# A megakernel of linear attention and a routed and shared feed-forward net: bounds read one expert ahead, the mean square placed in front of the dealing, the last stage's sums spread anew

## The chip, the cores and the metric

One core of one Trainium2 chip. The metric is the device time of one launch in microseconds; before the change three runs took 705.03, 705.13 and 709.88 us, so the median is 705.13 us.

## The reference

The input x is 4 sequences of 1024 tokens of width 256, 4096 tokens in all. All weights are float32.

```python
xn = layernorm(x)
# attention: 16 heads of 16, linear, no softmax
q, k = relu(xn @ Wq) / 4, relu(xn @ Wk) / 4
v, u = xn @ Wv, silu(xn @ Wu)
kv = einsum('bhlk,bhlv->bhkv', k, v)
o = einsum('bhlk,bhkv->bhlv', q, kv)
s = (o / rms(o) * u) @ Wo             # rms over the 16 of a head
# feed-forward on xn: 4 of 16 experts (width 176) for each token, and a shared one (width 704)
w, ids = top_k(softmax(xn @ gate_w.T), 4)
routed = sum over the 4 chosen e: w_e * (silu(xn @ g_e) * (xn @ u_e)) @ w2_e.T
shared = sigmoid(xn @ sgate_w.T) * (silu(xn @ g) * (xn @ u)) @ down.T
out = x + s * silu(shared + routed)
```

## The kernel before, in words

Products are made with split operands: a float32 value is taken as high + low in the float32r type (`w_hi`, `w_lo`), and each product is three matmuls (high by high, high by low, low by high). For each operand ScalarE (ACT) casts the high part out of PSUM and VectorE (DVE) subtracts to get the low part. So nearly all of TensorE's (PE's) work is released by the pair ACT, then DVE. The order on each engine is written out by hand, in one block per stage for each engine; semaphores tie them. At the border between two blocks all engines meet.

**Stage 1, `attention` (0 to 225 us).** 16 units of 256 tokens, in 4 blocks b of 4 units (a block is one sequence). For each unit n DVE takes `statistics(n)` and, for several units at once, the reciprocal square root by a chain of small steps (`inverse`, which calls `rsqrt_steps` with 11 links, each waiting for the one before), then `normalise(n)`. PE turns the unit (`transpose_x`, L777), ACT casts `xs_hi` (`high_x`, L382), DVE makes `xs_lo` (`low_x`, L560), and PE does `keys_values` (L793, into psKV), `gates` (L815 to L817, into psUG), `queries` (L793, into psQ) and `key_value_sums` (L839). The attention's output of block b - 1 is made during block b: `outputs(i)` for pairs i of tiles into psQ (L875), ACT's `square(i)` (L404), DVE's `mean_square(i)` (L609 sums the squares, L612 multiplies by the gate and so frees psQ), `inverse_norms`, `normed` (L623), PE's `turn` (L891), ACT's `turned` (L410), PE's `head_out` (L903) and ACT's `head_out` (L414). Because `queries` and `outputs` share the bank psQ, `queries(n + 2)` of a block waits until `mean_square(i + 3)` is done. Routing: `choose(b)`, PE's `ranks(b)` (L850 to L858), and DVE's `deal(b)` (L593 to L604), which gives the rows of 32 indirect DMAs by which GpSimd (POOL) scatters the block's tokens to their experts' places in HBM (L372). After block 3 DVE builds the tables `first` (the first tile of each expert) and `tile_row` (`tile_tables`), the semaphore `tables` says so, and the first unit of the shared expert runs beside the last block's output. The queue of SyncE (SP) loads tile 0 of the experts when all scatters have landed (L1216).

**Stage 2, `routed_experts` (225 to 514 us).** The tokens lie sorted by expert, in 71 tiles of 256 tokens; where an expert's tiles begin is known only at run time. Each engine runs, for each expert e, `expert_tiles`: its first tile, then a loop over g from `bounds[e] + 1` to `bounds[e + 1]`. The bounds are registers, read by `value_load` from `first` in SBUF (`bound`, L1264): three at the start of the stage, then the one for e + 3 behind expert e's first tile (on PE inside of it). For each tile PE does `up` (L1102), the transposes of the next tile in the middle of it (L1433), and `down` of the tile before (L1116); ACT and DVE split, gate and store (L1362, L1404, L1123 to L1158). SP loads the tiles into a ring of 4 (`load_tile` L1216 for tiles 1 to 3, each waiting for the one before to land, then `refill` L1290) and stores the results (L1298). POOL loads the experts' weights and splits them. Before the first tile PE runs filler matmuls, `keep_pace` (L1460), 12 ahead of the first transposes and 8 behind.

**Stage 3, `shared_and_finish` (514 to 705 us).** Two things run beside each other. The shared expert works on 7 chunks of 512 tokens in 6 steps each, 42 steps q: PE `up(q)` (L1704) and `down(q - 1)` (L1713), ACT `silu(q)` (L1598) and `high(q)` (L1605), DVE `hidden(q)` (L1625, in a sixth step L1627) and `low(q)` (L1632, in a sixth step L1634). In a sixth step, the next step's first product waits for `hidden`. The finish works on 16 tiles m of 256 tokens: POOL gathers the 4 experts' rows of each (8 indirect DMAs, L1569, a ring of 5 tiles), ACT begins the sum (`begin`, L1590), DVE adds six times (`add`, L1643), adds the shared part (`total`, L1658), ACT gates (`gated`, L1582), DVE multiplies and adds x (`product` L1664, `result` L1672), SP stores (L1553). `BEGIN[m]` is the step at which tile m begins; in each step every engine first does the shared expert's part and then what is due of the tiles.

## Time and profile before

| | us |
|---|---|
| median of the three runs | 705.13 |
| the profiled execution | 706.6 |
| its span in the trace | 704.9 |
| PE busy | 654.3 (93%) |
| DVE busy | 505.5 (72%) |
| POOL busy | 378.8 (54%) |
| ACT busy | 344.7 (49%) |
| mean granted clock of PE, share of full speed | 0.977 |

All instructions and waits of one execution are timed. The page gives each engine's busy time, the waits say who was waited for, the timeline lists instructions in order, and the windows give busy time by stretch. A line number is that of the kernel before, printed above. A matmul's duration overlaps with the next one's, so the distance from start to start is what it costs. PEld is the load of weights into PE, PEq, SPq and POOLq are the engines' instruction queues. A wait for several semaphores is put down to the last one. Idle time of an engine that nobody waits for costs nothing.

### The profile page before, as it was taken

Reading aid. Unit: us, or ns where it says so; the run is one execution under the profiler, and the core shown is the slowest. Engines: PE = TensorE matmul, PEld = TensorE weight load, DVE = VectorE, ACT = ScalarE, POOL = GpSimd, SP = SyncE. Lnnn points to the kernel's source line nnn. Section 1 sums busy time; section 2 is a strip of 40 time slices with the busy share of each in tenths; the row PEclk is TensorE's granted clock in tenths of the full one; section 3 lists DMA queues with packets and bytes.
Section 4 is the critical chain, followed back from the end, with each engine's and each line's share of the span. In section 5 each row is a group of like instructions: output and inputs, shape, how many; then the busy total and the mean of one; then the engine's idle time right before and its main releaser. Section 6 shows DMA issues by size and latency. Waiting matters only on the chain. (4 is left out here: it accounts for less than half of the span.)

```text
span 704.9 us, 17234 instructions
## 1 busy us (share of the span) xinstructions
PE 654.3 (93%) x4580; PEld 607.8 (86%) x4580; DVE 505.5 (72%) x1310; ACT 344.7 (49%) x772; POOL 378.8 (54%) x452
## 2 busy tenths in 40 slices
PE   8789999999997999999999999999889999999891
PEld 7679898898796999999999999999868887888781
DVE  6677939566885577777777777777625677777686
ACT  3345454454534465565656656565533434434432
POOL 0957777676771033333333334333057777777770
PEclk9899999999999999999999999999989999999995
DMA  8447549463741464766666656654433574554543
GB/s 288 143 155 236 197 143 298 165 224 119 233 165 53 136 196 157 225 197 222 187 207 215 195 184 218 196 157 135 134 117 96 183 221 128 154 158 133 152 129 102
DMA packets 83930, 122.53 MB, mean 174 GB/s; under 512 B 8864, under 2 KB 67232, under 8 KB 83744
## 3 DMA queue, kind: packets, MB, share of 16 engines
q1 hardware_dynamic: 69568, 79.08, 34.8%
q0 software_dynamic: 14304, 42.75, 19.4%
q8 instruction: 28, 0.46, 0.3%
q14 instruction: 30, 0.25, 0.1%
HBM read 66.48 MB, written 55.31 MB: 173 GB/s over the span
## 5 line engine op out<-in xcount | busy, mean ns | idle before, releaser
L1569 POOL DMA_INDIRECT ye<-yg,row x128 | 134.2, 1048 | 70.1 <-issue 37.5
L1228 POOL CAST w_hi<-w_raw 128x256 fp32r<-128x256 f32 x70 | 30.7, 481 | 141.0 <-PE e_psD L1116 141.0
L1128 ACT CAST e_hm_s<-e_hm 64x256 fp32r<-64x256 f32 x71 | 28.9, 407 | 100.4 <-PE e_psD L1116 100.4
L372 POOL DMA_INDIRECT xg<-stage,row_b x64 | 63.5, 992 | 26.1 <-issue 18.9
L1605 ACT CAST h_hi<-h 128x512 fp32r<-128x512 f32 (+1 forms) x42 | 26.0, 620 | 77.4 <-DVE h L1625 62.6
L1233 POOL TENSOR_TENSOR w_lo<-w_raw,w_hi 128x256 fp32r<-128x256 f32 (+1 forms) x70 | 56.6, 838 | 1.2
L1404 DVE TENSOR_TENSOR x_lo<-e_psX,x_hi 128x512 f32 (+1 forms) x72 | 49.8, 692 | 10.4 <-ACT x_hi L1362 6.8
L1147 DVE TENSOR_TENSOR e_hm_s<-e_hm,e_hm_s 64x256 fp32r<-64x256 f32 x71 | 35.6, 501 | 29.0 <-ACT e_hm_s L1128 28.2
L1142 DVE TENSOR_TENSOR e_hm<-e_psM,e_sgm 64x256 f32<-64x256 f32 x71 | 30.3, 426 | 27.9 <-ACT e_sgm L1123 27.3
L1102 PE MATMUL e_psG<-x_hi,w_hi 128*128 x142 | 45.8, 322 | 0.0
L1362 ACT CAST x_hi<-e_psX 128x512 f32 (+1 forms) x72 | 41.4, 575 | 7.2 <-PE e_psX L1433 6.9
L1625 DVE TENSOR_TENSOR h<-s_psU,sg 128x512 f32<-128x512 f32 x35 | 24.0, 687 | 28.1 <-PE s_psU L1704 24.4
L1433 PE MATMUL e_psX<-ident,rows 128*128 128x128 f32 x288 | 43.7, 274 | 0.0
L1102 PE MATMUL e_psM<-x_hi,w_hi 128*128 x142 | 41.5, 292 | 1.7 <-DVE x_lo L1404 1.7
L1370 ACT COPY y<-e_psD 128x512 f32 x71 | 40.9, 575 | 3.9 <-PE e_psD L1116 2.0
L1643 DVE SCALAR_TENSOR_TENSOR stage<-ye,weight,stage 128x256 f32<-128x256 f32 x96 | 40.9, 480 | 1.5 <-ACT stage L1590 1.3
L1116 PE MATMUL e_psD<-w_hi,e_hm_s 128*128 128x256 f32 x142 | 40.6, 286 | 1.5 <-DVE e_h_lo L1158 1.5
L1632 DVE TENSOR_TENSOR h_lo<-h,h_hi 128x512 fp32r<-128x512 f32 x35 | 24.2, 692 | 24.0 <-ACT h_hi L1605 24.0
L372 POOL DMA_INDIRECT xg<-xin,row_b x32 | 34.0, 1062 | 12.4 <-issue 9.4
L1102 PE MATMUL e_psM<-x_lo,w_hi 128*128 x142 | 40.2, 283 | 0.0
L1116 PE MATMUL e_psD<-w_lo,e_hm_s 128*128 128x256 f32 x142 | 40.2, 283 | 0.0
L1116 PE MATMUL e_psD<-w_hi,e_h_hi 128*128 128x256 f32 x142 | 40.2, 283 | 0.0
(262 smaller groups left out, 2346.9 us busy)
## 6 DMA issues: line engine op xcount, KB each, us to landing
stage<-xg SPq DMA_DIRECT2D x75, 256.0 KB, 2.8
yg<-y SPq DMA_DIRECT2D x71, 256.0 KB, 2.6
w_raw<-wffn POOLq DMA_DIRECT2D x14, 640.0 KB, 5.2
xin<-x SPq DMA_DIRECT2D x16, 256.0 KB, 3.6
yg<-zero SPq DMA_DIRECT2D x16, 256.0 KB, 4.6
xg<-zero SPq DMA_DIRECT2D x16, 256.0 KB
w_raw<-x SPq DMA_DIRECT2D x16, 256.0 KB, 4.5
out<-w_raw SPq DMA_DIRECT2D x16, 256.0 KB, 2.7
```

The costliest lines, as they stand in the source:

```text
L372: nc.gpsimd.indirect_dma_start(xg, bass.IndirectOffsetOnAxis(ap=row_b[:, b % 2, t, k:k + 1].bitcast(mybir.dt.uint32), axis=0), xn[b][:, t, ...
L1102: last = nc.tensor.matmul(pair[:, self.bank(r)], w[:, cols], xx(k), start=i == 0, stop=i == 5)
L1116: last = nc.tensor.matmul(out[s], h[:, at], w[:, d], start=first and i == 0, stop=last_of_sum and i == len(ops) - 1)
L1147: nc.vector.tensor_tensor(self.hm_s[HALF:P, self.half(b)], self.hm[0:HALF, :], f32(self.hm_s[0:HALF, self.half(b)]), ALU.subtract).then_in ...
L1228: last = nc.gpsimd.tensor_copy(w_hi[:, c:c + H], raw[:, c:c + H])
L1233: last = nc.gpsimd.tensor_tensor(w_lo[0:rows, c:c + H], raw[0:rows, c:c + H], f32(w_hi[0:rows, c:c + H]), ALU.subtract)
L1362: nc.scalar.copy(x_hi[:, :, bass.ds((g % 2) * T, T)], psX[:, :].rearrange("p (k t) -> p k t", k=KC)).then_inc(xh_ready, 1)
L1370: nc.scalar.copy(y[:, bass.ds(g % 2, 1), :].rearrange("p o n -> p (o n)"), psD[:, :]).then_inc(y_ready, 1)
L1404: nc.vector.tensor_tensor(x_lo[:, :, cols], psX[:, :].rearrange("p (k t) -> p k t", k=KC), f32(x_hi[:, :, cols]), ALU.subtract).then_inc(x ...
L1433: last = nc.tensor.transpose(psX[:, k * T + s * P:k * T + (s + 1) * P], rows[:, s, k * P:(k + 1) * P], ident[:, :])
L1569: nc.gpsimd.indirect_dma_start(ye[:, m % YRING, s, k, :], None, yg, bass.IndirectOffsetOnAxis(ap=row4[:, tile_of(m) + s, k:k + 1].bitcast( ...
L1643: nc.vector.scalar_tensor_tensor(out=f[:, m % 2, s], in0=ye[:, m % YRING, s, k, :], scalar=weight[:, k, t:t + 1], in1=f[:, m % 2, s], op0= ...
```

## The change

Four edits, and what goes with them.

1. In the first block, unit 3's statistics move in front of the first chain of square-root steps. One chain of 6 columns takes the place of two, of 4 and of 2 columns.
2. In blocks 1 to 3, `mean_square(i + 3)` stands in front of `deal(b)` instead of behind it.
3. The bound of expert 1 is read by PE, ACT and DVE at the end of stage 1, after `tables` (`begins`); expert 0 begins at the constant 0. In stage 2 each engine reads the bound for e + 2 instead of e + 3, and the three reads at the start are gone, as are PE's 20 fillers. One read more stands in the experts' loop (15 instead of 14).
4. In stage 3, `BEGIN` is 0.9 of a step earlier; one of a tile's adds lies between `hidden` and `low` in each of two steps, two behind `low`; total, gated, product and result stand 3, 4, 5 and 6 steps after `BEGIN` instead of 2, 3, 4 and 4.

```diff
@@ attention, ACT
                 high(5)
+                begins["act"] = first_bound(act, route, 1)
                 turned(LAST + 2)
@@ attention, DVE
-                for n in range(1, 3):
+                for n in range(1, UB):
                     statistics(n)
-                inverse(slice(NSQ + S, NSQ + 3 * S))
+                inverse(slice(NSQ + S, NSQ + TB))
                 normalise(1)
...
                     else:
-                        statistics(3)
-                        inverse(slice(NSQ + 3 * S, NSQ + TB))
                         for k in range(RSQRT_LINKS):
                             meanwhile(k)
...
+                    if b:
+                        mean_square(i + 3)
                     deal(b)
...
                     if b:
-                        mean_square(i + 3)
                         inverse_norms(b - 1, 1, lambda k: None, more)
...
                 hidden(5)
+                begins["dve"] = first_bound(dve, route, 1)
                 low(5)
@@ attention, PE
                 turn(LAST + 3)
+                pe.wait_ge(tables, 1)
+                begins["pe"] = first_bound(pe, route, 1)
                 head_out(LAST + 3)
@@
+def first_bound(eng, route, e):
+    return eng.value_load(route["first"][0:1, e:e + 1], min_val=0, max_val=NTILE - 4)
@@ routed_experts, expert_tiles
-            if len(bounds) == e + 3 and e + 3 <= E:
-                bounds.append(bound(eng, e + 3))
+            if len(bounds) == e + 2 and e + 2 <= E:
+                bounds.append(bound(eng, e + 2))
@@ routed_experts, ACT (DVE alike, behind its first copy of rows)
-                bounds = [bound(act, e) for e in range(3)]
                 high_x(0)
+                bounds = [0, begins["act"]]
@@ routed_experts, PE
-                bounds = [bound(pe, e) for e in range(3)]
-                keep_pace(12)
+                bounds = [0, begins["pe"]]
                 transpose(0)
-                keep_pace(8)
@@ shared_and_finish
-        BEGIN = [(m * 53 + 88) // 20 for m in range(NM)]
+        BEGIN = [(m * 53 + 70) // 20 for m in range(NM)]
...
-                        if q == BEGIN[m] + 3:
+                        if q == BEGIN[m] + 4:
                             gated(m)
...
-                for q in range(BEGIN[-1] + 5):
+                for q in range(BEGIN[-1] + 7):
+                    def adds(k0, k1):
+                        for m in range(NM):
+                            for k in range(k0, k1):
+                                if q == BEGIN[m] + 1 + k // 3:
+                                    add(m, k)
+
                     if q < NQ:
                         hidden(q)
+                        adds(0, 1)
+                        adds(3, 4)
                         low(q)
+                    else:
+                        adds(0, 1)
+                        adds(3, 4)
+                    adds(1, 3)
+                    adds(4, 6)
                     for m in reversed(range(NM)):
-                        for k in range(ADDS):
-                            if q == BEGIN[m] + 1 + k // S // 2:
-                                add(m, k)
-                        if q == BEGIN[m] + 2:
+                        if q == BEGIN[m] + 3:
                             total(m)
-                        if q == BEGIN[m] + 4:
+                        if q == BEGIN[m] + 5:
                             product(m)
+                        if q == BEGIN[m] + 6:
                             result(m)
```

DVE in block 1, around the deal, before. The first row is the end of the statistics; L593 to L604 are the deal, L609 and L612 `mean_square(i + 3)`, L617 the first step of `inverse_norms`.

```order
L541 TENSOR_SCALAR ms<-mv 128x2
L593 COPY before<-psR 128x16
L594 TENSOR_TENSOR slots<-psR,chosen 128x128
L597 TENSOR_TENSOR count_i<-before,ebase 128x16
L600 MAX slot<-slots 128x8 x8
L601 COPY slot<-slots 128x128
L604 TENSOR_SCALAR row_b<-slot 128x32
L609 TENSOR_REDUCE ms<-sq 128x32
L612 TENSOR_TENSOR u_sb<-psQ,u_sb 128x512
L617 TENSOR_SCALAR ms<-ms 128x64
```

The same place after the change:

```order
L544 TENSOR_SCALAR ms<-mv 128x2
L612 TENSOR_REDUCE ms<-sq 128x32
L615 TENSOR_TENSOR u_sb<-psQ,u_sb 128x512
L596 COPY before<-psR 128x16
L597 TENSOR_TENSOR slots<-psR,chosen 128x128
L600 TENSOR_TENSOR count_i<-before,ebase 128x16
L603 MAX slot<-slots 128x8 x8
L604 COPY slot<-slots 128x128
L607 TENSOR_SCALAR row_b<-slot 128x32
L620 TENSOR_SCALAR ms<-ms 128x64
```

The two instructions of the mean square moved ahead of the deal's six rows; nothing else changed place.

PE at the border from stage 1 to stage 2, before. L903 is `head_out`, L891 `turn`, TENSOR_LOAD the read of a bound, `e_psD<-ident` the fillers, `e_psX<-ident,rows` the transposes of the tile, L1102 the first product of tile 0.

```order
L891 MATMUL psR<-ident,u_sb 128x128 x4
L903 MATMUL psUG<-wo_sb,aT 128x256 x4
L277 UNCONDITIONAL_BRANCH
L1426 UNCONDITIONAL_BRANCH
L1264 TENSOR_LOAD first
L1264 ISA x2
L1264 TENSOR_LOAD first
L1264 ISA x2
L1264 TENSOR_LOAD first
L1264 ISA x2
L1460 MATMUL e_psD<-ident 128x128 x12
L1433 MATMUL e_psX<-ident,rows 128x128 x4
```

And after:

```order
L906 MATMUL psUG<-wo_sb,aT 128x256 x4
L894 MATMUL psR<-ident,u_sb 128x128 x4
L1217 TENSOR_LOAD first
L1217 ISA x2
L906 MATMUL psUG<-wo_sb,aT 128x256 x4
L279 UNCONDITIONAL_BRANCH
L1437 UNCONDITIONAL_BRANCH
L1444 MATMUL e_psX<-ident,rows 128x128 x4
L1109 MATMUL e_psM<-x_hi,w_hi 128x256
```

One read stands ahead of the last head_out, and between the border and the transposes nothing is left.

DVE from the last sixth step (q = 41) on, before. L1643 (L1648 after) are the adds, L1658 (L1663) the totals, L1664 (L1669) the products, L1672 (L1677) the results; each total is two rows' worth.

```order
L1627 TENSOR_TENSOR h<-s_psG,sg 64x512
L1634 TENSOR_TENSOR h_hi<-h,h_hi 64x512
L1643 SCALAR_TENSOR_TENSOR stage<-ye,weight,stage 128x256 x4
L1664 TENSOR_TENSOR stage<-stage,s_sb 128x512
L1672 TENSOR_TENSOR w_raw<-stage,w_raw 128x512
L1643 SCALAR_TENSOR_TENSOR stage<-ye,weight,stage 128x256 x2
L1658 SCALAR_TENSOR_TENSOR stage<-s_psD,gate,stage 128x256 x2
L1643 SCALAR_TENSOR_TENSOR stage<-ye,weight,stage 128x256 x4
L1664 TENSOR_TENSOR stage<-stage,s_sb 128x512
L1672 TENSOR_TENSOR w_raw<-stage,w_raw 128x512
L1643 SCALAR_TENSOR_TENSOR stage<-ye,weight,stage 128x256 x2
L1658 SCALAR_TENSOR_TENSOR stage<-s_psD,gate,stage 128x256 x2
```

And after:

```order
L1632 TENSOR_TENSOR h<-s_psG,sg 64x512
L1648 SCALAR_TENSOR_TENSOR stage<-ye,weight,stage 128x256
L1639 TENSOR_TENSOR h_hi<-h,h_hi 64x512
L1648 SCALAR_TENSOR_TENSOR stage<-ye,weight,stage 128x256 x2
L1677 TENSOR_TENSOR w_raw<-stage,w_raw 128x512
L1648 SCALAR_TENSOR_TENSOR stage<-ye,weight,stage 128x256 x3
L1669 TENSOR_TENSOR stage<-stage,s_sb 128x512
L1663 SCALAR_TENSOR_TENSOR stage<-s_psD,gate,stage 128x256 x2
L1677 TENSOR_TENSOR w_raw<-stage,w_raw 128x512
L1648 SCALAR_TENSOR_TENSOR stage<-ye,weight,stage 128x256 x6
L1669 TENSOR_TENSOR stage<-stage,s_sb 128x512
L1663 SCALAR_TENSOR_TENSOR stage<-s_psD,gate,stage 128x256 x2
```

One add stands between hidden and low; total, product and result of a tile no longer follow each other directly, and the last tile's six adds come in a row, ahead of the product of the tile before it.

## Rows read from the trace of the kernel before

**Rows 1.** The page's engine table: busy us (share of the span) and instructions.
```profile
PE 654.3 (93%) x4580; PEld 607.8 (86%) x4580; DVE 505.5 (72%) x1310; ACT 344.7 (49%) x772; POOL 378.8 (54%) x452
```

**Rows 2.** Timeline of 12 to 28 us: start us, us, engine, line, op, [idle before <-releaser].
```profile
13.76 0.76 DVE L536 BATCH_NORM_STATS2 stats<-xin 128x6 f32<-128x256 f32 x2
15.04 0.17 DVE L123 TENSOR_SCALAR msh<-ms 128x4 f32<-128x4 f32 x1
...
20.15 0.40 PE L815 MATMUL psUG<-w_hi,xs_lo 128*128 128x292 f32 x1 [1.40 <-DVE xs_lo L560]
...
23.99 0.58 ACT L382 CAST xs_hi<-psX 128x512 fp32r<-128x512 f32 x1 [0.47 <-PE psX L777]
...
27.34 0.61 PE L815 MATMUL psUG<-w_hi,xs_lo 128*128 128x292 f32 x1 [3.39 <-DVE xs_lo L560]
```

**Rows 3.** Timeline of block 1 (77 to 84 us), of 169 and of 216 us.
```profile
77.62 0.60 ACT L404 ACTIVATE sq<-psQ 128x512 f32<-128x512 f32 x1 [0.19 <-PE psQ L875]
...
81.84 0.17 DVE L604 TENSOR_SCALAR row_b<-slot 128x32 int32<-128x32 f32 x1
...
83.34 0.36 PE L793 MATMUL psQ<-xs_hi,w_hi 128*128 128x256 f32 x1 [1.43 <-DVE u_sb L612]
...
169.34 0.17 DVE L593 COPY before<-psR 128x16 f32<-128x16 f32 x1 [5.16 <-PE psR L858]
...
216.75 0.42 SPq L1216 DMA_DIRECT2D stage<-xg  x1
```

**Rows 4.** Waits: us in total, times, longest us; whole run, then blocks 2 and 3.
```profile
PE psQ L793 <- DVE u_sb L612: 4.2, 3, 1.4
...
POOL xg L372 <- DVE row_b L604: 1.8, 1, 1.8
...
POOL xg L372 <- DVE row_b L604: 3.0, 1, 3.0
```

**Rows 5.** Timeline of the border and the first five tiles, 222 to 247 us.
```profile
222.00 1.99 PE L903 MATMUL psUG<-wo_sb,aT 128*128 128x256 f32 x8 [0.73 <-ACT aT L410]
...
225.70 8.51 SPq L1216 DMA_DIRECT2D stage<-xg  x3
227.45 4.42 PE L1460 MATMUL e_psD<-ident 128*128 128x128 f32 x24 [3.46 <-issue]
...
234.22 0.36 PE L1102 MATMUL e_psM<-x_hi,w_hi 128*128 x1
...
242.42 0.60 PE L1433 MATMUL e_psX<-ident,rows 128*128 128x128 f32 x4
242.89 3.45 SPq L1290 DMA_DIRECT2D stage<-xg  x2
...
246.22 0.60 PE L1433 MATMUL e_psX<-ident,rows 128*128 128x128 f32 x4
```

**Rows 6.** Windows: busy us of PE, PEld, DVE, ACT, POOL, then clock, DMA, GB/s.
```profile
230.00:232.00 2.00, 2.00 (x11) 2.00 (x11) 0.00 (x0) 0.00 (x0) 0.00 (x0) 0.50 0.15 43
...
508.00:510.00 2.00, 0.85 (x7) 0.85 (x8) 0.85 (x2) 0.98 (x3) 0.00 (x0) 1.00 0.00 0
```

**Rows 7.** Waits of the last stage: us in total, times, longest us.
```profile
DVE h_lo L1632 <- ACT h_hi L1605: 24.0, 35, 0.7
PE s_psG L1704 <- DVE h L1627: 6.3, 5, 2.1
PE s_psD L1713 <- DVE h_hi L1634: 3.3, 1, 3.3
```

**Rows 8.** POOL's gathers: durations ns min/median/max; first and last start us; landing.
```profile
L1569 POOL DMA_INDIRECT ye<-yg,row x128: 942/947/1825, 515.3 to 686.8; - x128
...
ye<-yg,row POOLq DMA_INDIRECT x21, 2.9
```

**Rows 9.** Timeline of the tail, 690 to 705 us.
```profile
694.96 0.89 ACT L1590 ACTIVATE stage<-ye,weight 128x256 f32<-128x256 f32 x2
...
701.61 0.69 DVE L1672 TENSOR_TENSOR w_raw<-stage,w_raw 128x512 f32<-128x512 f32 x1
```

19 lines of the change are left out of this document (9 added, 10 removed).

## The prediction

> **What bounds the kernel now.** I read the engines' shares first: TensorE (PE) is busy for 654.3 of 704.9 us [rows 1], so only stretches in which it waits can give time back. Then I read the waits, stretch by stretch. In the middle (the routed experts, 242 to 507 us) PE hardly waits, and no edit there can help. It waits in four places, and the change touches each: the first 30 us [rows 2], once in each later block of the attention [rows 3, 4], the border to the experts [rows 5, 6], and the last stage with its tail [rows 7 to 9]. The reader is to see in each group what PE waits for, and what comes right behind that if it goes.
>
> The profiled execution took 706.6 us for its span of 704.9; the sum is made on the span. The median of the runs shown is 705.13, so I carry the same difference to it.
>
> **Start.** Before, VectorE (DVE) takes the statistics of units 1 and 2, one chain of square-root steps, and normalises. After low_x(1) come the statistics of unit 3 and a second chain. Only then does it reach low_x(2), for which PE waited 3.39 us before 27.34 [rows 2]. Now unit 3's statistics come first. They cost what unit 2's did, 15.04 - 13.76 = 1.28 us, so unit 1 reaches PE 1.28 us later: its gates begin at 21.43 instead of 20.15. Everything from there to low_x(2) is now work that PE, ScalarE (ACT) and DVE hand on without the second chain. The gates of unit 1 and the transposes of unit 2 took from 20.15 to the ACT copy at 23.99, that copy 0.58, low_x 0.68, handovers 0.1: 27.34 becomes 21.43 + 3.84 + 0.58 + 0.68 + 0.1 = 26.63. Gain 0.7 us. Unit 3's rows must have landed by 15.04; their load goes out right behind unit 2's, whose statistics at 13.76 waited for nothing, so I count no wait. Bounds: -1.3 (a loss, if the next wait absorbs all) and +2.0 (if PE's clock, which stood at half here, returns earlier because the second wait is shorter).
>
> **Mean square ahead of the deal.** In blocks 1 to 3, PE's queries(n+2) wait for mean_square(i+3), which DVE did behind the deal: 4.2 us in three waits, 1.4 each. In block 1 the deal ends at 82.0 while its input, the square, was ready at 78.2, before the deal could begin [rows 3, 4]. Now that input is read first, 1.3 us before PE comes, and the wait goes: 3 x 1.4 = 4.2 us. What is late next: the deal itself, by 1.3 us in blocks 1 and 2. Nothing on PE waits for it. GpSimd (POOL) scatters behind it, 32 DMAs a block. POOL waited 1.8 us for the deal of block 2 and 3.0 for that of block 3 [rows 4]. PE now reaches these 2.1 and 3.5 us sooner, less the 1.3 of block 2, so POOL's waits shrink to some 0.2 us but hold; the scatter ends 3.5 us earlier. Behind it the first tile's load goes out at 216.75 [rows 3], with the border at 224.8: 8 us for a load and its handover before, 6.6 after (the border itself comes 4.9 us sooner), and a load of this size and its handover took 4.1 us at the border (8.51 for three issues). In block 3 DVE stood idle for 5.16 us ahead of the deal (169.34), so there the move is free on DVE too. After it DVE works without a break (tables, weights), so its gain of 1.3 us lasts. I take 4.2; bounds 2.0 (POOL sets the pace) and 4.5.
>
> **Border.** Before, after the last head_out (222.00), each engine crosses the block's border and reads three bounds one after the other. SyncE (SP), which reads one value there, issues at 225.70; PE, which reads three, begins at 227.45. So a read takes (227.45 - 225.70) / 2 = 0.9 us, and the border stands at 224.8. Then PE runs twelve filler products (4.42 us) *before* the first transposes, though DVE's copy of the rows, begun at the same time, takes 0.43. The first product of tile 0 starts at 234.22 [rows 5]. Now one bound is read in front of the border. DVE and ACT read it where they wait for one another or for PE, PE in its wait of 0.73 us for aT ahead of 222.00: 0.9 - 0.73 = 0.15 us on the path. Behind the border: copy 0.43, transposes 0.6, ACT's copy 0.58 (after its table load of 1.28, which it makes beside the two), low_x 0.69, handovers 0.4. That brings tile 0 to 227.7, 6.5 us earlier.
>
> But 6.5 is not the gain. SP loads tiles 1 to 4 one after the other, each after the last has landed, and nothing in that chain is changed. Tile 4's load landed only just before the next issue at 242.89, held up by the weights on the same DMA engines. Its copy ends at 243.25 and its transposes can start at 243.3, where before they stood at 246.22 [rows 5]. The load behind it went out 3.06 us later (3.45 for two issues, less 0.39) against 3.8 us of PE work a tile (242.42 to 246.22), so from tile 5 on SP gets ahead. The border's gain is 246.22 - 243.3 = 2.9 us. I take 2.7 with the 0.15. The fillers took the slow clock on themselves: from 230 to 232, with fillers alone on PE, the granted clock was 0.50 of full speed, the lower of its two levels (1.2 and 2.4 GHz) [rows 6]. Without them the half clock falls into tiles 0 and 1, which lie ahead of the loads' wait and have 3.6 us of room. Bounds: -6.0 (the clock, a rival below) and 3.5. The extra bound read in the loop costs nothing: PE shows no idle time where such reads stand now.
>
> The Trainium skill speaks against this edit: in "TensorE: Matmul & The Clock Gate", section "HAM oscillation — how this bites in real kernels", bursts parted by waits put the array back to its low clock each time. This case's trace agrees with it as far as the 0.50 at the border goes; by that rule the result would be the first rival's.
>
> **Last stage.** PE waits there 6.3 us for DVE's hidden() of the sixth step, in five waits, and 3.3 before the last down(). DVE is why: it waits for ACT's high() 0.69 us in each of 35 steps, 24.0 us in all, and does four sums in one step [rows 7]. Now one sum lies in that gap in 32 steps (0.42 us each, 13 us of DVE time), three sums a step instead of four and two, product and result a step apart. The load behind low() ahead of a sixth step falls from up to 3.2 us to at most 1.6, against 1.3 of room. So of the 6.3 some 5.5 goes and of the 3.3 some 1.5: PE would be done 7 us earlier.
>
> What then ends the kernel is the gathers on POOL: 128 of them, the first at 515.3 and the last at 686.8, 1.35 us apart without a break from the stage's start; the last lands 2.9 us after its issue, at 689.7 [rows 8]. PE's end and this do not add up, the later one counts. Before, ACT began tile 15 only at 694.96 [rows 9], after it had gated tile 14, and from there to the last result's end took 702.30 - 694.96 = 7.34 us with tile 14's product and result inside. Now begin(15) stands ahead of gated(14) and waits for the gather alone, and result(14) lies beside gated(15): 7.34 - 0.69 = 6.65. So 689.7 + 6.65 = 696.35 against 702.30: 5.95, less 0.35 for handovers, 5.6 us. Begin is also a step earlier, and with PE faster ACT will stand some 2 us before the gather of tile 13 (landed at about 689.7 - 2 x 10.8 = 668.1), silu behind it; that is slack, since the end hangs on the last gather. Bounds: 2.1 and 9.0.
>
> **Sum.** 0.7 + 4.2 + 2.7 + 5.6 = 13.2 us; I take 13.0, since the attention's parts share POOL's last 0.2 us of cover. 704.9 - 13.0 = 691.9 in the span, 706.6 - 13.0 = 693.6 for an execution like the profiled one, 705.13 - 13.0 = **692.1** for the median.
>
> **The rivals.**
> *The clock takes the border's gain.* PE works in short pieces between landings. If it stays at half clock, the 12.0 us from 234.22 to 246.22 become 24.0, counted from 227.7: tile 4 at 251.7 instead of 243.3. 692.1 + 8.4 = 700.5. For it: 0.50 at the border [rows 6]. Against: at the experts' other end PE stood still for over 1 us in one stretch and the clock stayed at 1.00 (busy 0.85 of 2.00 us) [rows 6], and these waits are of that size. 0.10.
> *Gathers run slower.* They last from 0.94 to 1.82 us [rows 8]. If DVE's denser order slows all by 0.03 us, the last lands 128 x 0.03 = 3.8 us later: 695.9. 0.12. The Trainium skill, "SBUF — State Buffer", section "🔬 SBUF: two separate sides", says that DVE and GpSimd share one port pair as an exclusive lock; the spread of the gathers agrees with that, and by it those beside DVE's work are the long ones.
> *Gathers do not bind.* If POOL runs at its shortest, 0.94 + 0.3 us a gather, it ends over 10 us sooner and PE's end and DVE's tail decide: 3.4 more, 688.7. 0.08.
> *The attention's gain is lost,* since POOL's scatter sets the pace there: 2.2 and 0.7 gone, 695.0. 0.07.
> *Slower than before.* In the last stage ACT stands in begin() for a gather with silu() behind it; PE waits, and its clock falls for the rest of the stage. The 42 steps fill some 515 to 690 us, 4.2 us each, and one costs about as much again at half clock. From the fourth such step on (13.0 / 4.2 = 3.1) the kernel is slower than before; from tile 13 on six steps remain: 692.1 + 25 = 717. Against it: such a wait is 2 us, and PE has a down() to do meanwhile. 0.03.
> The forecast itself has 0.60, with a range of its own of 690.0 to 695.0.
>
> **How the numbers follow.** About 1% is what a measurement of this kernel can tell from no change: 698.1 to 712.2. Faster by over 1%: 0.60 + 0.12 + 0.08 + 0.07 = 0.87, from which I take 0.03 for sums of two rivals: 0.84. Within: 0.10 + 0.03 = 0.13. Slower: 0.03. The range from 688.5 to 698.5 leaves out the clock's case, the slower one and half a tail.
>
> **What would show it.** In the profile after: low_x(2)'s wait some 1.4 us; no wait of queries on the mean square, POOL still waiting a little for row_b in blocks 2 and 3; the first product of tile 0 within 3 us of the border but tile 4's transposes 18.5 us behind it, right after a landing; gathers still back to back, the last begin() right behind the last landing, and some 9.3 us from there to the end. I am wrong if the clock stands at 0.50 beyond tile 2, if PE waits before tile 5 and later, or if the gathers' mean leaves 1.03 to 1.07 us.

## The result, and the profile after the change

The changed kernel took 688.64 us in the median of four runs (688.42 to 689.57), the kernel before 705.85 us beside it. The ratio is 0.9747, with a 95% interval from 0.9709 to 0.9786. In a second comparison, run 9 below, it was 0.9770 (0.9746 to 0.9795). So some 17 us went, where 13.0 were forecast: the sign was right, the size too small. 0.9747 of 705.13 is 687.3, just below the forecast's range of 688.5 to 698.5; 688.64 itself, and 0.9770 of 705.13, which is 688.9, lie just inside it. One execution of the kernel with edit 2 alone (1082.73 us) and one of the kernel before (1301.69 us) stood far outside all others, in a slow state, and are left out of every ratio.

The engine table of the changed kernel's page answers to [rows 1]:

```profile
PE 649.5 (95%) x4540; PEld 603.6 (88%) x4540; DVE 498.0 (72%) x1298; ACT 345.8 (50%) x772; POOL 373.8 (54%) x452
```

The span is 686.9 us, 18.0 less than 704.9. PE's busy time fell by only 4.8 us; the rest is waiting that went. To see where, I cut both traces at three marks that both have: the start of the last copy of head_out on ACT, the start of the last copy of an expert tile's result (y 70), and the end of DVE's last result.

| | before | after | gain | forecast |
|---|---|---|---|---|
| start to last head_out | 224.03 | 218.08 | 5.95 | 4.9 |
| head_out to y 70 | 286.90 | 283.68 | 3.2 | 2.7 |
| y 70 to the last result | 191.37 | 182.49 | 8.9 | 5.6 |

PE at the start, answering to [rows 2] (timeline of 18 to 28 us):

```profile
19.31 1.11 PE L780 MATMUL psX<-ident,stage 128*128 128x128 f32 x4 [2.24 <-DVE stage L556]
21.83 0.61 PE L818 MATMUL psUG<-w_hi,xs_lo 128*128 128x292 f32 x1 [1.40 <-DVE xs_lo L563]
...
27.25 0.40 PE L818 MATMUL psUG<-w_hi,xs_lo 128*128 128x292 f32 x1 [1.40 <-DVE xs_lo L563]
```

The wait of 3.39 us for low_x(2) is now 1.40, as forecast, but the products stand at 27.25 and not at 26.63: low_x(2) itself gained nothing. The gain comes behind it. These windows (start:end, length, busy us of PE, PEld, DVE, ACT and POOL with counts, then the clock, the DMA share and GB/s) show that the clock is back from 26 us on:

```profile
20.00:22.00 2.00, 0.60 (x3) 0.20 (x3) 0.95 (x4) 0.58 (x1) 2.00 (x7) 0.50 0.50 131
...
24.00:26.00 2.00, 1.85 (x9) 1.44 (x7) 0.39 (x2) 0.51 (x3) 2.00 (x4) 0.50 1.02 336
26.00:28.00 2.00, 0.75 (x5) 0.76 (x6) 1.50 (x3) 0.47 (x1) 2.00 (x3) 0.98 0.51 155
```

In the attention PE waits for the mean square nowhere. What POOL still waits for the deal, in blocks 1, 2 and 3, answers to [rows 4]:

```profile
POOL xg L374 <- DVE row_b L607: 0.3, 1, 0.3
...
POOL xg L374 <- DVE row_b L607: 1.6, 1, 1.6
...
POOL xg L374 <- DVE row_b L607: 0.4, 1, 0.4
```

The border, answering to [rows 5]; the engines' timelines, with SP's queue and the copy of a result by ACT:

```profile
216.05 1.99 PE L906 MATMUL psUG<-wo_sb,aT 128*128 128x256 f32 x8 [0.73 <-ACT aT L412]
...
219.83 0.66 PE L1444 MATMUL e_psX<-ident,rows 128*128 128x128 f32 x4 [1.78 <-DVE rows L1429]
222.01 0.55 PE L1109 MATMUL e_psM<-x_hi,w_hi 128*128 128x256 f32 x1 [1.53 <-issue]
...
235.54 0.60 PE L1444 MATMUL e_psX<-ident,rows 128*128 128x128 f32 x4
...
239.00 0.40 SPq L1309 DMA_DIRECT2D yg<-y  x1
...
241.90 0.58 ACT L1381 COPY y<-e_psD 128x512 f32 x1 [2.32 <-DMA yg<-y]
...
242.62 0.38 PE L1123 MATMUL e_psD<-w_hi,e_hm_s 128*128 128x256 f32 x1 [1.26 <-ACT y L1381]
```

From head_out to the first product it is 5.96 us now (222.01 - 216.05), before 12.22. The transposes of tile 4 come 10.7 us earlier than before (246.22 to 235.54), that is 4.7 us beyond the 5.95 of the attention, where 2.7 was forecast. Then part is given back at a place that the forecast did not name. SP stores the first tile's result only at 239.00, behind its loads. The third result needs the first one's buffer, so ACT waits 2.32 us and PE behind it. Two us behind that wait PE's granted clock falls once more (windows):

```profile
244.00:246.00 2.00, 1.63 (x9) 1.59 (x8) 1.81 (x5) 1.25 (x3) 1.58 (x3) 0.63 0.35 111
246.00:248.00 2.00, 2.00 (x11) 2.00 (x11) 0.50 (x2) 0.96 (x2) 1.91 (x5) 0.52 0.55 182
```

The last stage's waits, answering to [rows 7], and POOL's gathers (a row of the grouped lines: count, busy us, mean ns, idle time before by releaser), answering to [rows 8]:

```profile
DVE h_lo L1637 <- ACT h_hi L1610: 14.5, 35, 0.7
...
PE s_psD L1729 <- DVE h_hi L1639: 1.6, 1, 1.6
PE s_psG L1720 <- DVE h L1632: 0.7, 3, 0.2
```

```profile
L1574 POOL DMA_INDIRECT ye<-yg,row x128 | 130.1, 1017 | 70.2 <-issue 38.4 <-POOLq L1287 31.5 <-DVE stage L1648 0.3
```

PE's 6.3 us for hidden are 0.7, its 3.3 for the last down() are 1.6. And a gather lasts 1017 ns in the mean. The same row of before says 1048:

```profile
L1569 POOL DMA_INDIRECT ye<-yg,row x128 | 134.2, 1048 | 70.1 <-issue 37.5 <-POOLq L1276 31.4 <-DVE stage L1643 1.2
```

The tail, answering to [rows 9] (timeline of ACT and DVE, from 675 us):

```profile
676.18 0.69 DVE L1669 TENSOR_TENSOR stage<-stage,s_sb 128x512 f32<-128x512 f32 x1
676.72 0.91 ACT L1595 ACTIVATE stage<-ye,weight 128x256 f32<-128x256 f32 x2 [3.34 <-DMA ye<-yg,row]
676.90 0.88 DVE L1663 SCALAR_TENSOR_TENSOR stage<-s_psD,gate,stage 128x256 f32<-128x256 f32 x2
677.69 0.68 DVE L1677 TENSOR_TENSOR w_raw<-stage,w_raw 128x512 f32<-128x512 f32 x1
...
678.29 2.46 DVE L1648 SCALAR_TENSOR_TENSOR stage<-ye,weight,stage 128x256 f32<-128x256 f32 x6
...
683.56 0.69 DVE L1677 TENSOR_TENSOR w_raw<-stage,w_raw 128x512 f32<-128x512 f32 x1
```

ACT waits for the last gather and begins tile 15 at 676.72, right behind its landing. But DVE works there without a break as well: its six adds for that tile begin at 678.29, behind the sums of tiles 13 and 14. This row alone does not tell which of the two sets the end; runs 5 and 6 do.

### The profile page after: what moved, and what is told of

It reads as the page before. It is cut to its first block and busy times, and to the rows that moved or that the text cites. A ratio compares the mean times of both kernels' runs of the same rounds, so it can differ in the third digit from the quotient of the medians.

```text
span 686.9 us, 17109 instructions
## 1 busy us (share of the span) xinstructions
PE 649.5 (95%) x4540; PEld 603.6 (88%) x4540; DVE 498.0 (72%) x1298; ACT 345.8 (50%) x772; POOL 373.8 (54%) x452
## 5 line engine op out<-in xcount | busy, mean ns | idle before, releaser
L1574 POOL DMA_INDIRECT ye<-yg,row x128 | 130.1, 1017 | 70.2 <-issue 38.4
L1154 DVE TENSOR_TENSOR e_hm_s<-e_hm,e_hm_s 64x256 fp32r<-64x256 f32 x71 | 35.4, 499 | 29.4 <-ACT e_hm_s L1135 28.7
L1109 PE MATMUL e_psG<-x_hi,w_hi 128*128 (+1 forms) x142 | 46.5, 327 | 0.0
L1109 PE MATMUL e_psM<-x_hi,w_hi 128*128 (+1 forms) x142 | 41.9, 295 | 1.9 <-issue 1.5
L1648 DVE SCALAR_TENSOR_TENSOR stage<-ye,weight,stage 128x256 f32<-128x256 f32 x96 | 43.1, 481 | 0.2
L1603 ACT ACTIVATE sg<-s_psG 128x512 f32<-128x512 f32 (+1 forms) x42 | 25.1, 598 | 32.6 <-PE s_psG L1720 32.4
L1109 PE MATMUL e_psM<-x_lo,w_hi 128*128 (+1 forms) x142 | 41.0, 288 | 0.0
L1109 PE MATMUL e_psM<-x_hi,w_lo 128*128 (+1 forms) x142 | 40.8, 287 | 0.0
L1109 PE MATMUL e_psG<-x_hi,w_lo 128*128 (+1 forms) x142 | 40.6, 286 | 0.0
L1109 PE MATMUL e_psG<-x_lo,w_hi 128*128 (+1 forms) x142 | 40.5, 285 | 0.0
```

The lines of the kernel that those rows point to most:

```text
L1109: last = nc.tensor.matmul(pair[:, self.bank(r)], w[:, cols], xx(k), start=i == 0, stop=i == 5)
L1574: nc.gpsimd.indirect_dma_start(ye[:, m % YRING, s, k, :], None, yg, bass.IndirectOffsetOnAxis(ap=row4[:, tile_of(m) + s, k:k + 1].bitcast( ...
L1648: nc.vector.scalar_tensor_tensor(out=f[:, m % 2, s], in0=ye[:, m % YRING, s, k, :], scalar=weight[:, k, t:t + 1], in1=f[:, m % 2, s], op0= ...
```

## The experiments

All runs are read by the same three marks. k_sb is ACT's fifth copy of keys, which tells how the start went; x 8 is ACT's cast of tile 8; silu 41 the last silu; "first to last gather" is the time between their starts, and the mean is that of a gather's duration. Each column is one profiled execution, in us. Run numbers are those of the labels.

| run | k_sb | head_out | to x 8 | to y 70 | y 70 to silu 41 | silu 41 to end | y 70 to end | first to last gather | mean |
|---|---|---|---|---|---|---|---|---|---|
| before | 41.80 | 224.03 | 39.09 | 286.90 | 173.99 | 17.38 | 191.37 | 171.49 | 1.048 |
| 1 start alone | 40.81 | 222.93 | 37.12 | 284.20 | 174.02 | 17.39 | 191.41 | 171.52 | 1.049 |
| 2 square alone | 41.85 | 219.69 | 38.28 | 285.76 | 173.81 | 17.40 | 191.21 | 171.33 | 1.047 |
| 3 bounds alone | 42.19 | 224.26 | 36.15 | 283.83 | 174.23 | 17.38 | 191.61 | 171.73 | 1.050 |
| 4 last stage alone | 41.72 | 223.85 | 37.91 | 284.57 | 168.14 | 13.87 | 182.01 | 166.90 | 1.010 |
| after | 40.23 | 218.08 | 37.19 | 283.68 | 168.98 | 13.51 | 182.49 | 167.74 | 1.017 |
| 5 half the gathers | 40.65 | 218.49 | 35.49 | 283.00 | 168.96 | 13.52 | 182.48 | 137.76 | 1.052 |
| 6 four gathers more | 42.30 | 220.05 | 37.53 | 285.37 | 168.94 | 18.36 | 187.30 | 171.74 | 1.008 |
| 7 SBUF twin | 42.08 | 220.16 | 35.58 | 283.77 | 170.46 | 16.38 | 186.84 | 172.51 | 1.054 |
| 8 PSUM twin | 42.16 | 219.94 | 35.41 | 283.42 | 170.38 | 13.84 | 184.22 | 168.75 | 1.026 |
| 9 after again | 37.66 | 215.40 | 36.03 | 286.04 | 168.92 | 13.50 | 182.42 | 167.68 | 1.016 |
| 10 result joined | 42.68 | 220.60 | 35.88 | 282.64 | 169.70 | 16.26 | 185.96 | 171.36 | 1.045 |
| 11 store first | 40.88 | 218.85 | 37.87 | 284.44 | 168.44 | 13.50 | 181.94 | 167.22 | 1.012 |
| 12 start warm | 38.47 | 216.44 | 36.03 | 284.01 | 167.77 | 14.74 | 182.51 | 167.90 | 1.018 |
| 13 fillers back | 42.57 | 220.27 | 35.53 | 283.15 | 169.19 | 13.51 | 182.70 | 167.97 | 1.018 |
| 14 adds behind | 40.57 | 218.35 | 35.76 | 282.72 | 170.84 | 13.91 | 184.75 | 169.61 | 1.031 |
| 15 begin 88 | 42.42 | 220.22 | 35.82 | 282.84 | 168.70 | 15.04 | 183.74 | 168.59 | 1.024 |

### Runs 1 to 4: each edit alone

The kernel before with one edit of the diff each. What was expected:

> The kernel before with edit 1 alone. Theory: the start is worth 1.6 us (in the profile of the changed kernel ACT's k_sb of unit 3 stands at 41.90, before at 43.46), of which 0.1 at low_x(2) and the rest behind it, since the clock is back at 1.00 from 27 us on. So the last head_out of stage 1 stands 1.6 us before 222.00, and the time falls by 1.6. Rival (the forecast's rival, the attention's gain lost): POOL's scatter sets the pace of the attention; PE's wait of 1.4 us for the mean square grows instead, head_out moves by under 0.5 us, and the time is that of before.

> The kernel before with edit 2 alone. Theory: the three waits of queries on the mean square (4.2 us) are gone and nothing takes their place: the last head_out 4.2 to 4.4 us before 222.00, the time 4.3 less. Rival: the scatter, 1.3 us later behind the deal, takes some back: head_out 2.0 to 3.0 us earlier, and SP's load of tile 0 would be what the first copy of rows waits for.

> The kernel before with edit 3 alone. Theory: from the last head_out to tile 4's transposes 19.5 us in place of 24.2 (a gain of 4.7), but ACT then waits over 2 us for the store of tile 0's result, which SP issues behind its chain of loads, PE stands behind it, and from tile 8 on only 2.0 us are left of the gain: the time falls by 2.0. Rival A (the forecast's): tile 4's transposes themselves come only 2.9 us earlier and nothing is given back behind them. Rival B: the clock is what takes the 2.7 us back, then it stands at 0.50 beyond tile 2.

> The kernel before with edit 4 alone. Theory: the last stage's gain belongs to this edit alone: from the first gather to the end 180.8 us in place of 189.6, time down by 8.9; the gathers' mean duration falls from 1.05 to about 1.02 us, because DVE's instructions no longer follow one another without a gap. Rival: the gathers' faster pace (3.8 us of the 8.9) is a matter of how the two engines happen to stand to one another; then their mean stays near 1.05 here and the gain is 5 to 6 us.

Times, beside 705.14 us for the kernel before (702.70 to 710.42): 705.59 (ratio 1.0008, 0.9981 to 1.0036), 703.27 (0.9974, 0.9938 to 1.0011), 704.27 (0.9983, 0.9956 to 1.0010) and 695.63 (0.9867, 0.9821 to 0.9912). The first three can't be told from no change by their times; only edit 4 can. The four medians together are 11.8 us less, where all four edits at once took 17.2; with intervals of 2 to 3 us on each, the times neither show nor exclude that the edits simply add up. The traces are finer, but each is one execution.

- Edit 2 moves head_out by 4.34 us (224.03 to 219.69), nothing taking its place up to there. All seventeen profiles agree: from k_sb to head_out the four kernels without this edit take 182.07 to 182.23 us, the thirteen with it 177.70 to 178.08. Its rival falls. The time fell by only 1.9 us where 4.3 were expected, but its interval holds both.
- Edit 1 moves head_out by 1.10 us here, where 1.6 were expected. Its time shows no gain; how much one execution's start differs from the next is seen at run 9.
- Edit 3: from head_out to y 70 it is 283.83 us. The four kernels without this edit have 284.20 to 286.90, in the mean 285.36. So the gain is 1.5 us, not 2.7. The thirteen kernels with it, run 3 included, take 282.64 to 286.04, in the mean 283.76, which is 1.6 less; the two groups overlap. To x 8 the means are 38.10 and 36.17, a gain of 1.9. ACT waits for the store, as in the changed kernel. The waits of run 3 (us in total, times, longest):

```profile
ACT y L1382 <- DMA yg<-y: 3.0, 2, 2.0
```

- Edit 4 brings all of the last stage's gain alone: 9.4 us (191.37 to 182.01), with the gathers' mean at 1.010 us, from 1.048. So their pace belongs to the edit, and the rival (chance) falls.

### Runs 5 and 6: do the gathers set the end?

```diff
 # run 5
-        GATHER = 16 * S * TOPK
+        GATHER = 16 * S * TOPK // 2
...
-                        for k in range(TOPK):
+                        for k in range(0, TOPK, 2):
...
-                    nc.vector.scalar_tensor_tensor(out=f[:, m % 2, s], in0=ye[:, m % YRING, s, k, :],
+                    nc.vector.scalar_tensor_tensor(out=f[:, m % 2, s], in0=ye[:, m % YRING, s, k // 2 * 2, :],
 # run 6
...
+                    if m % 4 == 3:
+                        if m > 3:
+                            pool.wait_ge(spare_in, 16 * (m // 4))
+                        nc.gpsimd.indirect_dma_start(
+                            spare[:, :], None, yg,
+                            bass.IndirectOffsetOnAxis(ap=row4[:, tile_of(m), 0:1].bitcast(mybir.dt.uint32), axis=0)
+                        ).then_inc(spare_in, 16)
```

> The changed kernel; POOL makes only the gathers of k = 0 and 2 (64 of 128), and the adds of k = 1 and 3 read the rows of k = 0 and 2 in their place; DVE, ACT and PE do the same work. Theory: at the end DVE's own backlog (11.5 us without a break behind the last low) stands as late as the last landing, so the time falls by at most 1 us. Rival (the forecast's reason): the gathers alone set the end; with 64 fewer the time falls until PE's end and DVE's tail decide, by 2 us or more.

> The changed kernel with one gather more (into a spare tile) ahead of tiles 3, 7, 11 and 15, 132 in all. Theory: the gathers and DVE are nearly level at the end, DVE 0.7 us behind the last begin(), so of 4 x 1.3 = 5.2 us some 4.5 reach the time. If the gathers have slack of more than that, as the rival has it where DVE's backlog is the only bound, the time rises by less than 2 us.

Run 5 took 688.33 us, and its last stage 182.48 us against 182.49: with half the gathers gone, not a tenth of a microsecond. DVE's chain behind PE is as late as the gathers. Run 6 took 695.26 us; its last stage is 4.8 us longer, while silu 41 stays where it was. The last gather starts 4.0 us later behind the first (171.74 against 167.74), and it landed 4.7 us after its start where the changed kernel's took 2.9; so of a landing some 5.8 us later 4.8 reached the end. The waits of run 6 behind 660 us show who waits:

```profile
ACT stage L1604 <- DMA ye<-yg,row: 13.3, 3, 9.4
```

So the two are nearly level in the changed kernel. Slower gathers cost most of their delay and faster ones bring nothing. In the kernel before, the last gather took 5.4 us to land, not the 2.9 that is the median of the last ones, so it landed at 692.2, 10.1 us ahead of the end at 702.30. ACT did not wait for it (begin at 694.96), and the order of DVE and ACT behind PE set the end.

### Runs 7, 8 and 10: what makes a gather long?

I laid DVE's instructions beside the gathers. The longest gather of before and what DVE did meanwhile (timelines of POOL and of DVE):

```profile
553.39 1.82 POOL L1569 DMA_INDIRECT ye<-yg,row  x1 [0.30 <-issue]
```

```profile
552.51 1.26 DVE L1643 SCALAR_TENSOR_TENSOR stage<-ye,weight,stage 128x256 f32<-128x256 f32 x3
553.70 0.68 DVE L1664 TENSOR_TENSOR stage<-stage,s_sb 128x512 f32<-128x512 f32 x1
554.41 0.69 DVE L1672 TENSOR_TENSOR w_raw<-stage,w_raw 128x512 f32<-128x512 f32 x1
```

The gather begins within the adds and ends at 555.21, 0.83 us behind the end of the product (554.38). The result that follows does not hold it up again. Two gathers in a row from the same trace, the first begun within hidden(), the second within low():

```profile
526.79 0.95 POOL L1569 DMA_INDIRECT ye<-yg,row  x1 [0.30 <-issue]
528.04 1.40 POOL L1569 DMA_INDIRECT ye<-yg,row  x1 [0.30 <-issue]
```

```profile
526.55 0.69 DVE L1625 TENSOR_TENSOR h<-s_psU,sg 128x512 f32<-128x512 f32 x1 [2.14 <-PE s_psU L1704]
527.92 0.69 DVE L1632 TENSOR_TENSOR h_lo<-h,h_hi 128x512 fp32r<-128x512 f32 x1 [0.69 <-ACT h_hi L1605]
```

The second ends at 529.44, again 0.83 us behind the end of low() (528.61). So the gather seems to stand still while the instruction runs, and to need a fixed 0.82 us or so behind it. Nearly all long gathers show this. Of the 46 that took over 0.957 us, before as well as after, 44 end 0.81 to 0.83 us behind the end of a DVE instruction whose two sources both lie in SBUF (low(), an add, a product, a result, or a total in the chunk whose shared part lies in SBUF), and none behind one with a source in PSUM; the other two are the first two gathers of the stage. Of the gathers that begin within low() in steps of 128 rows, more than 0.12 us ahead of its end, 16 before and 17 after, each took from 0.97 to 1.43 us. Of those that begin so within hidden(), one of whose sources lies in PSUM, 17 before and 13 after, none took over 0.955. A few get through all the same, and why isn't shown: one begun at 613.81, at the very start of a sixth step's low(), took 0.94, and so did several begun just as one add followed another. The twins put this to the test.

```diff
 # run 7 (run 8 has psU[:, 0:H] in place of s_sb[:, 0, :])
...
+                        nc.vector.tensor_tensor(twin[:, :], s_sb[:, 0, :], sg[:, 0:H], ALU.mult)
                         nc.vector.tensor_tensor(h[:, q % 2], psU[:, :], sg[:, :], ALU.mult).then_inc(h_made, 1)
 # run 10
                         if q == BEGIN[m] + 5:
                             product(m)
-                        if q == BEGIN[m] + 6:
                             result(m)
```

> The changed kernel with one DVE instruction more in each of 35 steps, ahead of hidden's: a product of 128x256 whose two sources both lie in SBUF (s_sb, sg), result into a spare tile. Theory: a gather of POOL that starts while DVE is within an instruction with both sources in SBUF lasts until that one ends; so the gathers' mean duration rises over 1.02 us (by 35 x 0.42 us x a share, up to 0.03), and more than with the twin whose first source lies in PSUM. Rival: a gather's length has to do with DMA traffic, not with DVE's sources; then this and the PSUM twin have the same mean.

> The same as the SBUF twin with its first source in PSUM (psU) in place of s_sb. Theory: the gathers' mean duration stays within 0.01 of the changed kernel's 1.02 us, and no long gather overlaps the twin. Rival: the mean is that of the SBUF twin.

> The changed kernel with the result of a tile put back right behind its product, as before the change, in one step. Theory: what made the gathers shorter is that DVE no longer has product and result, both with all sources in SBUF, in a row; so the sum of what gathers last beyond 0.945 us goes from 9.4 up to 12 or more, the last gather starts 2 to 3 us later, and the time rises by 2 to 3 us. Rival: the shorter runs of adds did it; then the gathers stay at 1.01 to 1.02 us and the time moves by under 0.7.

The grouped rows of the gathers in runs 7, 8 and 10:

```profile
L1575 POOL DMA_INDIRECT ye<-yg,row x128 | 134.9, 1054 | 70.1 <-issue 37.8 <-POOLq L1287 31.4 <-DVE stage L1650 0.9
```

```profile
L1575 POOL DMA_INDIRECT ye<-yg,row x128 | 131.3, 1026 | 70.1 <-issue 38.4 <-POOLq L1287 31.4 <-DVE stage L1650 0.3
```

```profile
L1574 POOL DMA_INDIRECT ye<-yg,row x128 | 133.7, 1045 | 70.2 <-issue 38.4 <-POOLq L1287 31.5 <-DVE stage L1648 0.3
```

Both twins delay PE alike (silu 41 at 170.46 and 170.38), but the one with both sources in SBUF brings the mean to 1054 ns, the one from PSUM to 1026, and the stages differ by 2.6 us; the times were 693.78 and 690.79 us. The difference is not the twin's alone. By the instruction behind whose end a long gather ends, 1.8 us of the 4.8 that run 7 has over the changed kernel fall on the twin (three gathers, two of them of 1.81 us), the rest mostly on low() and the adds, which stand elsewhere against the gathers. In run 8 no long gather ends behind a twin. Its 1026 is within what was expected.

Run 10 is the plainest. With the result right behind its product, gathers exceed 0.945 us by 12.8 us in all, where the changed kernel has 9.2 and the kernel before 13.3. Some 2.1 of these 3.6 us stand behind products and results, the rest behind low() and the adds, which move against the gathers. The last stage takes 185.96 us, 3.5 more than after. The time was 694.72 us against run 9's 688.10, 6.6 more, where 2 to 3 were expected. What goes beyond 3.5 is of the size by which starts differ (head_out at 220.60 and 215.40 in the two profiles, below); that it is the starts in the other executions too is not shown.

### Runs 14 and 15: the other parts of edit 4

```diff
 # run 14
+                        low(q)
                         adds(0, 1)
                         adds(3, 4)
-                        low(q)
 # run 15
-        BEGIN = [(m * 53 + 70) // 20 for m in range(NM)]
+        BEGIN = [(m * 53 + 88) // 20 for m in range(NM)]
```

> The changed kernel with the two adds that stand between hidden and low put behind low. Theory: the adds in ACT's gap are what relieves PE (5.0 us by silu 41, counted from y 70): without them PE waits again ahead of sixth steps, silu 41 comes 2 to 5 us later (168.5 to 169 us after y 70 in the changed kernel, 174.0 before), and the time rises by 2 to 4 us. Rival: it is enough that no step has more than three sums; then silu 41 stays within 0.5 us.

> The changed kernel with BEGIN as before (88 in place of 70, 0.9 of a step later). Theory: the stage's steps keep their length, but the last tile's sums stand a step later, behind the last silu, so that DVE's work behind the last low() grows by about a step's sums: time up by 2 to 4 us, last gather unchanged within 1 us (167.7 us behind the first). Rival: the gathers set the end and the order behind them counts for nothing: under 0.7 us.

Run 14 took 690.79 us, its last stage 184.75, 2.3 more than after. Silu 41 is 1.9 us later, just short of the 2 expected, and PE's wait for the sixth hidden is back at 2.3 us from 0.7. Run 15 took 691.12 us, its last stage 183.74, 1.25 more, less than the 2 expected; all of it is behind silu 41. So of edit 4's 8.9 us, undoing the split of product and result gives back 3.5, the adds' place 2.3, the earlier begin 1.25. If these add up, which no run tried, 1.9 us are left for what none of them undid: that a step has three sums at most, and total and gate a step later.

### Runs 9 and 12: the start

```diff
 # run 12
                 queries(0)
+                keep_pace(4)
                 transpose_x(1)
+                keep_pace(2)
                 gates(1)
                 transpose_x(2)
+                keep_pace(2)
                 gates(2)
```

> The changed kernel once more, unchanged, beside the three that follow. Theory: its start has two outcomes (ACT's fifth k_sb at 40.2 to 40.7 us, or at 42.1 to 42.3 us, by when PE's granted clock returns), so its time spreads over some 2 us: 688.4 to 690.6. Rival: the earlier four runs show all there is, 688.4 to 689.6.

> The changed kernel with filler products on PE in its three waits of the start: 4 ahead of the transposes of unit 1, 2 behind them, 2 behind those of unit 2. Theory: PE's waits of 2.2 to 2.9 and twice 1.4 us are what brings its granted clock to 0.50 from 19 to 27 or 31 us; with work in them it stays at 1.00, and the fifth k_sb comes at 38 to 39.5 us in place of 40.2 to 42.3: time down by 1 to 3 us. Rival: the clock falls all the same, or the fillers delay the transposes, and nothing is gained.

Run 9, with the changed kernel's own instructions, took 688.10 us (687.48 to 690.79), and its profile has a third outcome, which neither theory had: the clock never falls.

```profile
20.00:22.00 2.00, 1.00 (x7) 1.00 (x8) 0.69 (x1) 0.22 (x1) 2.00 (x7) 1.00 0.42 127
22.00:24.00 2.00, 1.29 (x11) 1.05 (x9) 0.44 (x3) 1.35 (x3) 2.00 (x7) 1.00 0.89 335
```

In run 6, whose start is the same code, it was at 0.50 as late as this:

```profile
28.00:30.00 2.00, 2.00 (x8) 2.00 (x9) 2.00 (x4) 0.20 (x1) 2.00 (x4) 0.50 0.00 0
```

The table shows the price. In the eleven profiles of kernels with both attention edits and without run 12's fillers, head_out stands at 215.40 once, at 218.1 to 218.9 four times, and at 219.9 to 220.6 six times. Edit 2 alone is at 219.69. The clock held in the first, was back by 28 us in the four, and after 30 in the six. Against 219.69 that is 4.3 us less, 0.8 to 1.6 less, and 0.3 to 0.9 more. But part of these differences stands ahead of edit 1: PE's first transposes begin between 8.04 and 9.05 us in these profiles, at 9.04 in run 2 and at 8.58 in the kernel before. From them to k_sb the four kernels without edit 1 take 32.8 to 33.2 us. So edit 1 is worth some 3.5 us where the clock holds (29.57), 0.4 to 0.9 where it comes back by 28 us (run 1's own profile included), and a loss of 0.2 to 1.2 where it comes back after 30. What decides among the three no run shows. Run 12, with work in PE's waits, has 1.00 in every window from 15 to 32 us and head_out at 216.44. Its time of 687.25 us (0.9760 of before, 0.9733 to 0.9787) can't be told from run 9's (0.9770), where 1 to 3 us less were expected. That its start was at full clock in every execution isn't shown; one was profiled.

### Runs 11 and 13: the border

```diff
 # run 11
+                store(0)
+                refill(LAG)
                 for i in range(2 * EARLY):
-                    with sp.Fori(i * EVERY, (i + 1) * EVERY) as g:
+                    with sp.Fori(i * EVERY or 1, (i + 1) * EVERY) as g:
 # run 13
...
                 bounds = [0, begins["pe"]]
+                keep_pace(12)
                 transpose(0)
+                keep_pace(8)
```

> The changed kernel with SP's first store put ahead of the load of tile 6. Theory: SP's queue gave back 2 to 2.7 us of the border's gain: ACT waited 2.3 us for the store of tile 0's result. With the store some 2 to 3 us earlier this wait is gone or under 0.5 us, and tile 8's x_hi comes 1.5 to 2.5 us earlier after the last head_out (37.2 us in the changed kernel). Time down by 1.5 to 2.5. Rival: the load of tile 6, now behind the store, is waited for instead; no gain.

> The changed kernel with PE's 20 fillers back (12 ahead of the transposes of tile 0, 8 behind them). From the last head_out's copy to the last y of the experts (y 70) the changed kernel takes 283.0 to 286.0 us. Theory: what comes behind tile 4 is paced by SP's queue and the DMAs, so the fillers' 3 to 4.4 us ahead of tile 0 cost at most 1.5 us there, and the half clock no longer falls into tiles 0 and 1: 284 to 286.5 us, time up by 0 to 1.5. Rival: the fillers were all loss, and 3 us or more of it come back.

Run 11 failed as an improvement: 688.27 us, and 37.87 us from head_out to x 8. Its store went out earlier and the wait that it was to remove is gone, but another came behind:

```profile
ACT y L1383 <- DMA yg<-y: 3.5, 1, 3.5
PE e_psD L1123 <- ACT y L1383: 2.5, 1, 2.5
```

That later store went out at 242.59 and took 4.7 us to land, where stores take 2.5 in the median; ACT got on at 247.56, and PE's clock fell behind its wait (0.55 at 248 to 250 us). No load of the experts' weights was under way (the last had landed at 236.9, the next went out at 250.05), while POOL split weights without a break (busy 2.00 of 2.00 us from 246 to 248). What slowed that store was not tried and stays open. So a better order in SP's queue was not enough.

Run 13 took 690.23 us, with a start of the slowest kind (k_sb at 42.57). From head_out to y 70 it is 283.15 us, below the 284 to 286.5 expected and within the 282.64 to 286.04 of those without fillers. Tile 0's cast stands 2.0 us later (4.52 behind head_out in place of 2.52), and by x 8 nothing of it is left. So the fillers' removal brought nothing that this profile shows. What edit 3 gains is the two reads and what little of them reaches the transfers' pace.

## Why the prediction was right in sign and too small

**Start: mis-sized.** Forecast 0.7 us. The chain of low_x(2) was as described, but at half clock it took until 27.25 instead of 26.63. Against that the clock came back sooner than before, which the forecast had only as its upper bound. In the profiled pair the whole start made 1.65 us (5.95 less edit 2's 4.3), of which 0.5 stood ahead of the edit (first transposes at 8.08 in place of 8.58). Over all profiles, counted from those transposes, it is from -1.2 to 3.5, and the upper end lies beyond the forecast's bound of 2.0: the clock can stay up altogether.

**Mean square: right.** 4.2 forecast, 4.3 measured in the profiles. POOL's waits for the deal shrank but held, in block 2 to 1.6 us rather than 0.2.

**Border: too large, and its reason half right.** Tile 4's transposes came sooner than the cap allowed (16.7 us behind the border, which I set 0.9 ahead of SP's issue at 219.75; 18.5 forecast): SP's loads followed one another in 3.3 to 4.8 us where before they took 3.3 to 5.5. Then the store, which I had not followed, and the clock took most of that back. Alone, the edit is worth 1.5 us and not 2.7. The clock's rival was right in kind: in the changed kernel's profile PE's clock fell in tile 0, was back at 1.00 from 228 on, and fell again from 244 to 248, beyond tile 2, which the forecast had named as a sign of being wrong:

```profile
222.00:224.00 2.00, 1.99 (x9) 2.00 (x10) 0.43 (x1) 0.33 (x1) 0.00 (x0) 0.50 0.00 0
...
228.00:232.00 4.00, 4.00 (x35) 4.00 (x36) 2.88 (x7) 1.92 (x6) 1.15 (x2) 1.00 0.41 114
```

The rival's size was not: it had 8.4 us. Runs 5, 7, 8, 10 and 14 have the same waits and 1.00 in every window from 216 to 256, and reach x 8 after 35.4 to 35.9 us where the changed kernel took 37.19; run 5 waits 2.19 us for its store, like the changed kernel's 2.32. From this I estimate that the falling clock cost that one execution some 1.5 us up to x 8. The same stretch in run 5:

```profile
244.00:248.00 4.00, 3.62 (x31) 3.48 (x30) 3.06 (x8) 2.36 (x6) 3.40 (x7) 1.00 0.47 146
```

The forecast's argument against the rival had looked too soon: in the kernel before the clock was at 1.00 in the pause of 508 to 510 us, but at 0.50 behind it:

```profile
512.00:514.00 2.00, 0.00 (x0) 0.00 (x0) 0.00 (x0) 0.00 (x0) 0.00 (x0) 0.50 0.39 131
```

By the rule that I cited from the Trainium skill, "TensorE: Matmul & The Clock Gate", section "HAM oscillation — how this bites in real kernels", each wait would have put the array back; the changed kernel's trace agrees, behind the two waits of 1.78 and 1.53 us and behind that of 1.26 us at 242 us. The five profiles just named, with the same waits and 1.00 throughout, do not, and in run 9's it was at 1.00 from 224 us on already.

**Last stage: the step that failed.** It gained 8.9 us where 5.6 were forecast. PE's part held: 7 us earlier were forecast, 5.0 by silu 41 and 1.7 in the last wait were measured. What failed is "What then ends the kernel is the gathers on POOL", at a pace of 1.35 us that I took over from before. The pace was not POOL's own. A gather that meets a DVE instruction with both sources in SBUF mostly ends 0.82 us behind that instruction's end, and the edit took apart the places where this cost most: behind products, gathers lost 3.3 us before and 0.6 after, in all 13.3 and 9.2. The gathers came 1.32 us apart, and the last one 3.75 us sooner relative to the first. Their mean fell to 1.017 us, outside the 1.03 to 1.07 that the forecast had named. Run 10 restores the old pace within 0.2 us, and its last stage, 185.96, is what the forecast gives: 191.37 - 5.6 = 185.8. The forecast had this mechanism only as a loss (DVE's denser order slows the gathers), and the sign was the other way. With faster gathers DVE's chain is level, so more speed on POOL brings nothing (run 5). The rival "Gathers do not bind" (0.08) comes out almost to the digit, 688.7 against 688.64. In the last stage this is more than luck: its conclusion, that DVE's tail decides, is what run 5 shows, and its 3.4 us are the 3.3 measured. But its condition, gathers of 0.94 us, did not hold (1.017), and the rest of its sum was no better than the forecast's. Luck had a part too in the landing: the forecast took 689.7 from the median of 2.9 us, where the last gather before took 5.4 and landed at 692.2. With that its own sum would have given a gain of 3.1 in place of 5.6; the changed kernel's last gather took 2.9 again.

The Trainium skill says in "SBUF — State Buffer", section "🔬 SBUF: two separate sides", that a DVE instruction with two SBUF inputs takes the port pair shared with GpSimd for the whole instruction, against a GpSimd operation that reads SBUF. The gathers within low() and hidden() agree with that, if a gather counts as such an operation, by its row numbers that lie in SBUF. I used the rule as a risk and did not go through the diff with it.

**The sum.** 1.65 + 4.3 + 3.2 + 8.9 = 18.05 us in the profiled pair, against 0.7 + 4.2 + 2.7 + 5.6, from which I took 0.2. Some 1.3 us of the 3.2 came behind y 8 (237.13 us from there to y 70 before, 235.87 after), where before had two waits of 0.9 us for stores. No edit changes the code there, and such waits differ between executions of one kernel: run 9 took 286.04 us from head_out to y 70, with five of them.

## What to carry to other kernels

A queue's pace read from a trace is not a constant of that queue. Where GpSimd issues indirect DMAs beside a dense VectorE, count the runs of VectorE instructions with both sources in SBUF, and see what an edit does to them: splitting one such pair in each tile was worth 3.5 us here. Take a landing from its own row, not from the median, when the end hangs on that one. Follow what stands behind the wait that goes, in the same queue (a store behind loads), before crediting its gain. And where a clock or a transfer falls differently from one execution to the next, one profile of each kernel doesn't size an edit of 2 us; cut several profiles at the same marks.
